# The dense layers of the last half block in two groups of 128 samples

## The diff under test

Each dense layer of the last half is done for samples 0 to 127 and then for samples 128 to 255. Every group has PSUM banks of its own: 8 for layer 1 (two groups of 4), 4 for layer 2, 2 for layer 3, taken from the same ring of 8. Layer 1 does the bottom part and the pair part of a bank together; layer 2 no longer leaves its last chunk for the end; the store waits for both groups.

```diff
+    SIDES = 2
+    SIDE = HALF // SIDES
+    def tail_1(g, m):
+        return TAIL + g * M1 + m
+    def tail_2(g, m):
+        return TAIL + SIDES * M1 + g * M2 + m
+    def tail_y(g):
+        return TAIL + SIDES * (M1 + M2) + g
+    def side(g):
+        return slice(g * SIDE, (g + 1) * SIDE)
...
-                sp.wait_ge(dense_act, (M2 + 1) * (i + 1))
+                sp.wait_ge(dense_act, (M2 + 1) * (i + SIDES if is_half(i, LAST) else i + 1))
...
-            for m in range(M1):
-                layer1_low(LAST, m)
+            for g in range(SIDES):
+                for m in range(M1):
+                    dve.wait_ge(h1_high, M1 * (LAST + g) + m + 1)
+                    low_part(h1[:, LOW, m, side(g)], dense_at(LAST, tail_1(g, m))[:, 0:SIDE],
+                             h1[:, HIGH, m, side(g)]).then_inc(dense_dve, 1)
...
-            layer1(LAST)
-            layer2(LAST, 0)
-            layer2(LAST, 1)
-            layer3(LAST)
+            for g in range(SIDES):
+                for m in range(M1):
+                    act.wait_ge(densed, DENSE * LAST + tail_1(g, m) + 1)
+                    bank = dense_at(LAST, tail_1(g, m))[:, 0:SIDE]
+                    nc.scalar.activation(bank, bank, ACT.Relu, bias=b1s[:, m:m + 1]).then_inc(relu_done, 1)
+                    act.wait_ge(relu_done, M1 * (LAST + g) + m + 1)
+                    nc.scalar.copy(h1[:, HIGH, m, side(g)], bank).then_inc(h1_high, 1)
+            for g in range(SIDES):
+                for m in range(M2):
+                    act.wait_ge(densed, DENSE * LAST + tail_2(g, m) + 1)
+                    nc.scalar.activation(h2[:, m, side(g)], dense_at(LAST, tail_2(g, m))[:, 0:SIDE], ACT.Relu,
+                                         bias=b2s[:, m:m + 1]).then_inc(dense_act, 1)
+            act.wait_ge(out_done, 16 * LAST)
+            for g in range(SIDES):
+                act.wait_ge(densed, DENSE * LAST + tail_y(g) + 1)
+                ks = slice(g * GROUP // SIDES, (g + 1) * GROUP // SIDES)
+                nc.scalar.copy(y[:, :].rearrange("p (j k) -> p k j", k=GROUP)[:, ks, :],
+                               dense_at(LAST, tail_y(g))[0:1, 0:SIDE].rearrange("p (k j) -> p k j", j=J)).then_inc(dense_act, 1)
...
+                    elif TAIL <= freed:
+                        pe.wait_ge(dense_dve, M1 * i + freed - TAIL + 1)
...
-            for m in range(M1):
-                layer1_bottom(LAST, m)
-            for m in range(M1):
-                layer1_pairs(LAST, m)
-            for chunks in (range(M1 - 1), [M1 - 1]):
+            pe.wait_ge(bot_low, LAST + 1)
+            for g in range(SIDES):
+                for m in range(M1):
+                    bank = dense_bank(LAST, tail_1(g, m))
+                    split_product(bank[:, 0:SIDE], lambda a: w1b[:, a, m * 128:(m + 1) * 128], lambda b: botT[:, b, side(g)],
+                                  first=True)
+                    for c in range(3):
+                        n = CHUNKS[c]
+                        if g == m == 0:
+                            pe.wait_ge(pair_low, 3 * LAST + c + 1)
+                        last = split_product(bank[:, 0:SIDE], lambda a: w1p[0:n, a, c, m * 128:(m + 1) * 128],
+                                             lambda b: pairT[0:n, b, c, side(g)], end=(c == 2))
+                    last.then_inc(densed, 1)
+            for g in range(SIDES):
                 for m in range(M2):
-                    layer2(LAST, m, chunks)
-            layer3(LAST)
+                    bank = dense_bank(LAST, tail_2(g, m))
+                    for c in range(M1):
+                        if m == 0:
+                            pe.wait_ge(dense_dve, M1 * (LAST + g) + c + 1)
+                        last = split_product(bank[:, 0:SIDE], lambda a: w2s[:, a, c, m * 128:(m + 1) * 128],
+                                             lambda b: h1[:, b, c, side(g)], first=(c == 0), end=(c == M1 - 1))
+                    last.then_inc(densed, 1)
+            for g in range(SIDES):
+                bank = dense_bank(LAST, tail_y(g))
+                for c in range(M2):
+                    pe.wait_ge(dense_act, (M2 + 1) * LAST + g * M2 + c + 1)
+                    last = nc.tensor.matmul(bank[0:1, 0:SIDE], w3s[:, c:c + 1], h2[:, c, side(g)],
+                                            start=(c == 0), stop=(c == M2 - 1))
+                last.then_inc(densed, 1)
```

## What the kernel has to compute

```python
e = stack([tbl_f[ids[:, f]] for f in range(27)], axis=1)      # 2048 x 27 x 128
x = einsum('bfd,bgd->bfg', e, e)[lower triangle]              # 2048 x 351
h = concatenate([bottom, x, bottom], axis=1)                  # 2048 x 607, bottom is 2048 x 128
h = maximum(h @ W_top1 + b_top1, 0)                           # 607 x 512
h = maximum(h @ W_top2 + b_top2, 0)                           # 512 x 256
y = h @ W_top3                                                # 256 x 1
```

## The kernel as it stood

| | before |
|---|---|
| time, median of 3 runs | 455.58 us (454.88 to 456.75) |
| profiled execution: its time, its span | 456.24 us, 454.4 us |
| TensorE matmul busy | 401.5 us, 88% of the span, 3222 records |
| TensorE weight load busy | 379.3 us, 83% |
| VectorE, ScalarE, GpSimd busy | 283.1, 175.2, 289.5 us |
| granted TensorE clock, mean | 0.985 of full |

### Its profile

The page is one execution under the profiler, slowest core; times in us unless marked ns, Lnnn a source line. Parts: engine busy times, 40 slices in busy tenths (PEclk is TensorE's granted clock), DMA queues, the critical chain, the costliest instruction groups (busy, mean ns, idle before and its releaser), DMA issues.

```text
span 454.4 us, 9416 instructions
## 1 busy us (share of the span) xinstructions
PE 401.5 (88%) x3222; PEld 379.3 (83%) x3222; DVE 283.1 (62%) x862; ACT 175.2 (39%) x394; POOL 289.5 (64%) x279
## 2 busy tenths in 40 slices
PE   0735799989998999989998899989999899999987
PEld 0625689779997999879988899889998899889976
DVE  3794949973489237963589236983489236963241
ACT  2223364226423453235422463226422463226444
POOL 6777777777758777687768777777747777300000
PEclk9896999999999999999999999999999999999999
DMA  5999721847142652636243541748124641610000
GB/s 132 225 240 263 181 77 48 177 89 128 52 134 65 108 97 55 149 78 124 52 103 87 97 97 52 175 90 125 52 73 110 103 98 53 154 42 1 1 2 0
DMA packets 38730, 45.30 MB, mean 100 GB/s; under 512 B 19809, under 2 KB 31593, under 8 KB 38707
## 3 DMA queue, kind: packets, MB, share of 16 engines
q1 hardware_dynamic: 28380, 25.38, 28.7%
q0 software_dynamic: 8704, 17.84, 14.6%
q10 hardware_dynamic: 1623, 1.79, 1.6%
HBM read 39.01 MB, written 5.97 MB: 99 GB/s over the span
## 4 chain that ended last, share of the span: by engine, by line
PE 70%; DVE 11%; ACT 6%; issue 5%; SPq 4%; DMA 2%; ACTq 2%; DVEq 0%
PE ps_build L677 25%; PE ps_gram L704 24%; PE ps_dense L713 14%; DVE hot L395 7%; ACT embT L511 4%; PE ps_build L687 3%; SPq L261 3%; ACT embT L519 2%; DMA raw<-tbl_dram 2%; PE ps_dense L750 2%; ACTq L491 2%; PE ps_gram L713 1%; DVE gram L404 1%; DVE table L371 1%; SPq L262 1%
## 5 line engine op out<-in xcount | busy, mean ns | idle before, releaser
L356 POOL DMA_INDIRECT rows<-tbl_dram,idx x272 | 288.7, 1061 | 101.0 <-issue 76.5
L677 PE MATMUL ps_build<-hot,table 125*128 125x256 f32 x1280 | 172.0, 292 | 42.6 <-ACT embT L511 21.7
L677 PEld LDWEIGHTS ps_build<-hot,table 125*128 125x128 f32 x1280 | 160.8, 196 | 53.1 <-issue 22.0
L395 DVE TENSOR_SCALAR hot<-id_raw,vocab 125x256 fp32r<-125x256 int32 x640 | 191.8, 373 | 12.7 <-PE ps_build L677 6.8
L704 PE MATMUL ps_gram<-embT 128*128 128x104 f32 x1024 | 126.6, 274 | 3.9 <-ACT embT L519 3.8
L704 PEld LDWEIGHTS ps_gram<-embT 128*128 128x128 f32 x1024 | 120.6, 192 | 8.6 <-ACT embT L519 4.6
L404 DVE COPY gram<-ps_gram 32x208 f32<-32x208 f32 x128 | 46.7, 365 | 90.1 <-PE ps_gram L704 88.1
L511 ACT COPY embT<-ps_build 128x512 f32<-128x512 f32 x40 | 31.2, 779 | 143.8 <-PE ps_build L677 129.0
L526 ACT COPY gram<-ps_gram 32x208 f32<-32x208 f32 x128 | 41.4, 324 | 63.4 <-PE ps_gram L704 62.0
L519 ACT COPY embT<-ps_build 128x512 f32<-128x512 f32 (+1 forms) x80 | 43.9, 553 | 3.4 <-PE ps_build L687 2.6
L687 PE MATMUL ps_build<-ident,rows 128*128 128x128 f32 x272 | 43.2, 274 | 2.2 <-ACT embT L511 2.2
(11 more groups left out here) (55 smaller groups left out, 108.2 us busy)
## 6 DMA issues: line engine op xcount, KB each, us to landing
id_raw<-ids_onehot_dram SPq DMA_DIRECT2D x40, 256.0 KB, 5.5
gram_dram<-gram SPq DMA_DIRECT2D x7, 832.0 KB, 6.6
raw<-tbl_dram SPq DMA_DIRECT2D x10, 448.0 KB
rows<-tbl_dram,idx POOLq DMA_INDIRECT x272, 2.5
bot<-bottom_dram SPq DMA_DIRECT2D x8, 128.0 KB, 5.6
w1p_raw<-w_pairs_dram ACTq DMA_DIRECT2D x1, 720.0 KB, 17.9
raw<-tbl_dram SPq DMA_DIRECT2D x10, 52.0 KB
w_raw<-w_dram ACTq DMA_DIRECT2D x1, 512.0 KB, 19.2
```

What stands on the lines that cost most here:

```text
L356: nc.gpsimd.indirect_dma_start(rows[:, t, s * D:(s + 1) * D], None, tables[f], bass.IndirectOffsetOnAxis(idx[:, 2 * i + t, f:f + 1], 0)).t ...
L395: last = nc.vector.tensor_scalar(hot[0:VP, q, v0, v, :], id_raw[0:VP, p % ID_SLOTS, q, :], vocab[0:VP, row:row + 1], None, ALU.is_equal)
L677: last = nc.tensor.matmul(bank[:, q * HALF:(q + 1) * HALF], table[0:VP, 2 * p + q, bits, row:row + D], hot[0:VP, q, v0, v, :], start=(v0 = ...
```

## Measured

Slower: a run takes 1.4% more time than it did.

The changed kernel took 462.53 us, median of ten executions; those of the kernel before beside them 455.28 us. The ratio, without executions at a lower granted clock, is 1.0135, 95% interval 1.0105 to 1.0164: two of the ten and one of four later ones took over 476 us at a mean clock of 0.95, at a place that stays open since no trace of one was kept, and the first profiled one took 469.75 us, with 0.90 from 100 to 150 us, long before the changed code. The kernel became 1.35% slower, by about 6.1 us. A second set of runs gave a ratio of 1.0147 (1.0126 to 1.0168).

A forecast was written before the change was run, and what follows sets the result against it. The prediction took TensorE to bound the kernel in the last half's dense layers. Added matmuls, +8.6 us, and a shorter finish, -0.9 us, gave +7.7 us, or 463.2 us, range 457.6 to 467.0.

The forecast's parts named there:

- TensorE bounds the dense layers of the last half: Layers 1 and 2, last half: TensorE runs from 441.68 to 450.17 us with no wait worth naming.
- A matmul of 128 moving columns costs 0.118 to 0.124 us: Layers 1 and 2, last half: weight load sets the pace, so 72 more matmuls add 8.5 to 8.9 us.
- The end: After layer 2, to the last copy: overlap and half-wide final work take an estimated 0.9 us off 2.30 us.
- Short matmuls bound by their columns: Dense layers, last half: 0.06 us each, 144 take what 72 took, 454.7 us; no separate chance given.
- A middle pace of 0.085 us: Dense layers, last half: each matmul at 0.085 us gives 458.4 us; no separate chance given.
- a number type that pays like f32: Dense layers, last half: single pass lost at fewer columns, 0.23 us each, about 479 us; no separate chance given.
- The sum: Whole kernel: +8.6 us for added matmuls and -0.9 us at the finish give +7.7 us, or 463.2 us.

## Review

### Why the prediction was right

Cause of the outcome: in the dense layers of the last half the pace of TensorE is set by loading 128 stationary columns for each matmul, about 0.112 us, and the change doubles the number of matmuls from 72 to 144 while it halves the moving columns. Layers 1 and 2 went from 8.49 to 16.31 us. Cutting the stationary columns of those 144 matmuls to 64 took 6.96 us off and made the kernel as fast as the one before (ratio 0.9997); giving them 256 moving columns instead of 128 added only 1.20 us; 64 moving columns left the pace at 0.112 us for as long as the clock was full.

The prediction's steps:

- *TensorE bounds the dense layers of the last half, with no wait to hide.* Right. Layers 1 and 2 are one unbroken run of matmuls before and after the change, at a granted clock of 1.00 in both.
- *A matmul of 128 moving columns costs 0.118 to 0.124 us, as the load of its weights does; that adds 8.5 to 8.9 us.* Right in kind, a little large: 0.113 us, and +7.82 us. The reading came from the feature products, whose busy time over count is 0.124 us for each record of 104 columns. That quotient is not a pace: it counts the latency of the last record of every run again, some 0.16 us. One unbroken run of 16 of those records took 1.93 us, so 0.111 us each, in the same trace of the kernel before, and the same shape run by itself took 0.113 us; the clock was 1.00 in both. And the 0.118 us of before belonged to 256 moving columns, which by themselves cost 0.120 us with 128 stationary ones: before, columns and loads were nearly level. The Trainium skill has a rule for the load: in "TensorE: Matmul & The Clock Gate", section "LDWEIGHTS (loading the stationary operand)", it takes the number of stationary columns divided by 1.2, in ns, which gives estimates of 107 ns for 128 and 53 ns for 64. The traces agree within 5 to 7 ns, with paces of 0.112 and 0.060 us. The Trainium skill's section "Back-to-back issue gap" of the same page states about 81 ns for each matmul at 128 moving columns; the fp32r stream here measured 112 ns, and the measurement decides.
- *The end, from the last matmul of layer 2 to the last copy of y, gets 0.9 us shorter, as layer 3 and the copy of the first group run beside layer 2 of the second.* The size came out, 0.92 us, but that overlap did not happen, so the size was partly luck. In the order of the program layer 3 of the first group stands behind layer 2 of the second, and the trace shows it there: it takes 0.54 us and hides the last relu, which is half as wide (0.37 us, 0.48 before). The copies of y both come at the very end, 0.38 + 0.37 us, more than the one copy of 0.60 us. The gain is the relu and the half of layer 3 that now overlap.
- *The rivals.* Short matmuls bound by their columns, 0.06 us each, would have given 454.7 us. The kernel with 64 moving columns speaks against it where its clock was full. Blocks of 24 matmuls put behind the kernel before rule it out: with 128 stationary columns, 192, 128 and 64 moving ones took 2.8 us each. A middle pace of 0.085 us (458.4 us) did not appear, nor did a number type that pays like f32, 0.23 us each, once it has fewer columns (479 us): fp32r ran at 0.112 us with 128 columns and the same with 192.
- *The sum.* The forecast was +8.6 - 0.9 = +7.7 us, or 463.2 us (the terms add up to 463.3); the terms by trace are +7.8 and -0.9, together +6.9. The ratios of the two sets of runs give +6.1 and +6.7 us; the remainder is within the scatter of the executions of the kernel before, 454.7 to 457.2 us.

### What to carry to other kernels

Splitting the moving side of a matmul stream in two doubles its weight loads. It is free only where each matmul's moving columns, per piece, still take longer than its weight load. Here, in fp32r with 128 stationary columns, a matmul of 256 moving columns took 0.120 us and one of 192, 128 or 64 took 0.11 us, so either piece of a split of 256 would cost nearly as much as the whole. Before splitting for overlap, compare what the overlap can hide (here 0.9 us of a 2.3 us end) with the added loads (here 72 at 0.11 us). A group elsewhere in the trace with the same stationary width and fewer moving columns gives the price beforehand, if it is read from one unbroken run, less the latency of its last record, and not from busy time over count of the whole group.

### What was not expected of the hardware

The granted clock fell while TensorE was never idle. In the kernel whose 144 matmuls had 64 moving columns instead of 128, with 128 stationary ones, it went from 1.00 to 0.50 some 4 us after the first of them, with TensorE and its weight loads busy for 3.00 of the 3.00 us shown ahead of the fall, and it stayed there to the end of both layers, 24 us later: 0.213 us for each matmul instead of 0.112. One execution was profiled; all four had a mean clock of 0.952 to 0.960 and took 473.3 to 475.1 us. Where blocks of 24 matmuls of other shapes were put behind the kernel before (one execution), the clock fell as the block of 128 stationary and 64 moving columns ended, and again, with f32, in that of 128 and 32; between the two it became full again while 64 stationary and 256 moving columns ran. With 128 stationary columns and 128 moving ones (the changed kernel, two profiles) or 256 (one profile) it stayed at 1.00 through both layers, and also with 64 stationary and 128 moving ones. So an engine that the profile counts as busy throughout lost 2.4 GHz here, and the falls came in matmuls of few moving columns behind wide weight loads; what sets them off is not shown. The section "What's actually happening" of the Trainium skill's page "TensorE: Matmul & The Clock Gate" says that the clock is set by how busy the engine has recently been; these traces agree only if busy is not what the profile counts as busy.
